# Row maxima of four heads in one VectorE instruction, and the last row sums inverted on ScalarE by ln and exp

**Profile.** One profiled execution on the slowest core, in us unless ns is written; L12 is line 12 of the kernel. 1 busy time (PEld: TensorE's weight loads), 2 busy tenths in 40 slices (PEclk: granted clock), 3 DMA queues, 4 the chain that ended last, 5 costly groups with the idle time before them and its releaser, 6 DMA issues.

```text
span 8183.3 us, 224930 instructions
## 1 busy us (share of the span) xinstructions
PE 6823.9 (83%) x99744; PEld 4218.3 (52%) x99744; DVE 5119.6 (63%) x6512; ACT 3254.2 (40%) x4736; POOL 2495.9 (31%) x1738
## 2 busy tenths in 40 slices
PE   7879999999987679999999986767676888888886
PEld 2236666666652246666666655555443444444444
DVE  7878898999964468888888862232222444444431
ACT  7855556666641045555665540000011222222231
POOL 0036566666531246566665530000000000000000
PEclk8889999999997789999999995555676777777786
DMA  0011111111110011111111110000001000000001
GB/s 15 1 36 45 41 46 41 48 49 42 48 45 0 0 44 42 44 45 46 44 45 46 40 30 0 0 0 0 0 15 42 1 1 1 1 1 1 1 11 46
DMA packets 85141, 205.20 MB, mean 25 GB/s; under 512 B 17424, under 2 KB 42256, under 8 KB 81936
## 3 DMA queue, kind: packets, MB, share of 16 engines
q1 hardware_dynamic: 84240, 191.50, 7.9%
HBM read 64.56 MB, written 1.05 MB: 8 GB/s over the span
## 4 chain that ended last, share of the span: by engine, by line
PE 71%; DVE 13%; issue 7%; ACT 6%; POOL 1%; DMA 1%; DVEq 0%; POOLq 0%; SPq 0%; ACTq 0%
PE ps L692 12%; PE ps L740 8%; PE ps L789 4%; PE ps L1441 4%; PE ps L709 4%; PE ps L755 3%; PE ps L1725 3%; PE ps L1755 3%; PE ps L799 2%; PE ps L778 2%; PE ps L1774 2%; PE ps L723 2%; PE ps L2114 1%; PE ps L2144 1%; DVE g_rec L1536 1%
## 5 line engine op out<-in xcount | busy, mean ns | idle before, releaser
L648 POOL TENSOR_TENSOR b_sp<-b_raw,b_tab 128x512 f32<-128x512 f32 x768 | 1176.8, 1554 | 148.7 <-ACT b_raw L830 142.7
L692 PE MATMUL ps<-b_wqkv,b_xs 128*128 128x512 f32 x2304 | 1141.0, 618 | 20.7 <-DMA b_xs<-b_y 10.2
L740 PE MATMUL ps<-b_vp,b_pt 32*32 32x64 f32 x24576 | 731.2, 216 | 33.0 <-issue 23.6
L740 PE MATMUL ps<-b_v,b_pt 32*32 32x64 f32 x24576 | 724.5, 214 | 39.5 <-issue 39.5
L654 POOL TENSOR_TENSOR b_a<-b_a,b_inv 128x1024 f32<-128x1024 f32 x192 | 490.5, 2555 | 798.9 <-DVE b_a L1009 798.9
L740 PEld LDWEIGHTS ps<-b_vp,b_pt 32*32 32x32 f32 x24576 | 554.3, 105 | 332.4 <-issue 328.3
L1070 POOL COPY g_ws<-g_w 128x384 f32 x16 | 8.1, 509 | 2283.1 <-DVE resid L1555 2281.6
L1817 ACT ACTIVATE g_pr<-ps 128x512 f32<-128x512 f32 x704 | 366.4, 601 | 837.6 <-PE ps L1755 772.2
L942 DVE TENSOR_TENSOR b_a<-b_raw,b_tab 128x1024 f32<-128x1024 f32 x384 | 610.7, 1590 | 87.9 <-ACT b_raw L830 85.8
L692 PEld LDWEIGHTS ps<-b_wqkv,b_xs 128*128 128x128 f32 x2304 | 410.9, 192 | 438.4 <-issue 396.1
L830 ACT COPY b_raw<-ps 128x1024 f32<-128x1024 f32 x384 | 389.0, 1013 | 576.6 <-PE ps L692 575.1
(11 more groups left out here) (316 smaller groups left out, 13171.3 us busy)
## 6 DMA issues: line engine op xcount, KB each, us to landing
b_vp<-b_v SPq DMA_DIRECT2D x192, 384.0 KB, 3.5
b_vp<-b_v SPq DMA_DIRECT2D x192, 128.0 KB, 3.4
m_w<-in_wexp SPq DMA_DIRECT2D x32, 578.0 KB, 4.5
b_wqkv<-in_watt SPq DMA_DIRECT2D x12, 1536.0 KB, 7.7
b_xs<-b_y SPq DMA_DIRECT2D x384, 32.0 KB, 2.8
f_x<-b_y SPq DMA_DIRECT2D x96, 128.0 KB
b_wf<-in_wffn SPq DMA_DIRECT2D x12, 537.5 KB, 4.7
b_wo<-in_watt SPq DMA_DIRECT2D x12, 512.0 KB, 4.9
```

The source lines that it names most:

```text
L648: m = nc.gpsimd.tensor_tensor(out[:, :, c, :], raw[:, :, 1 - c, :], sin, ALU.mult)
L692: m = nc.tensor.matmul(bank(k, at[name] + n), xs[:, :], k.b.wqkv[:, INNER * part + 512 * n:INNER * part + 512 * n + 512], start=True, stop ...
L740: m = nc.tensor.matmul(k.ps[rows, BANK * t.pv + 64 * head:BANK * t.pv + 64 * head + 64], pt[rows, head % 2, head // 2 % 4, c, :], v[rows, ...
```

**Old kernel.**

- time, median of 3 runs: 8191.63 us (8183.7 to 8195.05)
- profiled execution: time, span: 8185.19 us, 8183.3 us
- mean granted TensorE clock: 0.841
- busy: PE, DVE, ACT, POOL: 6823.9, 5119.6, 3254.2, 2495.9 us
- chain that ended last: PE 71%, DVE 13%, issue 7%, ACT 6%
- stage G, its 8 turns: from about 6363 us on; first maximum 6366.6, last reciprocal 7865.1 us

**Reference program.**

```python
# stage G, 16 heads, DH = 8, WIN = 128, DIL = 4; B and S are read from x: 2 and 1024
s_loc = jnp.einsum('bnihd,bnjhd->bnhij', qw, kw) * scale      # windows of 128 tokens
o_loc = jnp.einsum('bnhij,bnjhd->bnihd', softmax(s_loc), vw)
s_dil = jnp.einsum('bighd,bjghd->bghij', qd, kd) * scale      # every fourth token
o_dil = jnp.einsum('bghij,bjghd->bighd', softmax(s_dil), vd)
s_glb = jnp.einsum('bihd,bjhd->bhij', q, k) * scale           # all 1024 tokens
o_glb = jnp.einsum('bhij,bjhd->bihd', softmax(s_glb), v)
return (o_loc + o_dil + o_glb) * (1.0 / 3.0) @ w_out
# stage E: y = L @ (P @ (N @ v)), L and N softmaxes against 64 landmarks, P an iterated inverse
```

**Patch.** In stage G a unit of the maxima is now four heads over one bank each, instead of one head over two banks: for each tile of 128 queries two units, one for each half of the keys, then four units for the dilated kind. One `tensor_reduce` takes the maxima of all four heads (128x2048 for the global kind); the two halves go to `mcs[0]` and `kn` and are joined by one small `tensor_tensor` at the end. The local maxima are one reduction of 128x512 for each tile instead of four of 128x128, the dilated ones two of 128x1024 for each residue instead of four of 128x512. The matmuls have the same shapes and number in another order, four heads after each other; two units are in flight, four banks each.

At the end of each turn of E and of G (its third kind), ScalarE takes ln and then exp(-x) of the row sums in halves of 512 columns, in place of VectorE's reciprocal of 128x1024, and VectorE multiplies (and in G adds) in halves. The first two kinds of G keep the reciprocal.

```diff
+def inverse_scalar(act, k, n, first, p):
+    nc, s = k.nc, k.s
+    for c in range(NCH):
+        act.wait_ge(s.g_bc, n * NCH + c + 1)
+        nc.scalar.activation(k.g.rec[:, CH * c:CH * c + CH], bank(k, first + c), ACT.Ln).then_inc(s.g_norm, 1)
+    for c in range(NCH):
+        act.wait_ge(s.g_norm, p + (c + 1))
+        half = k.g.rec[:, CH * c:CH * c + CH]
+        nc.scalar.activation(half, half, ACT.Exp, scale=-1.0).then_inc(s.g_norm, 1)
+
+def last_vector(dve, k, p, add=None):
+    nc, s = k.nc, k.s
+    for c in range(NCH):
+        half = slice(CH * c, CH * c + CH)
+        dve.wait_ge(s.g_norm, p + (NCH + c + 1))
+        out = k.g.acc if add is None else k.g.t
+        i = nc.vector.tensor_tensor(out[:, half], k.g.y[:, half], k.g.rec[:, half], ALU.mult)
+        if add is not None:
+            i.then_inc(s.g_own, 1)
+            dve.wait_ge(s.g_own, add + c)
+            acc = k.g.acc[:, :].rearrange("p (m r) -> p r m", r=DIL)[:, 2 * c:2 * c + 2, :]
+            i = nc.vector.tensor_tensor(acc, acc, k.g.t[:, half].rearrange("p (r m) -> p r m", r=2), ALU.add)
+    i.then_inc(s.g_acc, 1)
...
@@ nystrom_scalar (E), and the same after the third kind in mixed_scalar (G)
             results_scalar(act, k, a.first_norm + it, 4, a.first_pv + (it + 1) * 4)
+            inverse_scalar(act, k, a.first_norm + it, 4, a.first_inv + it * 2 * NCH)
@@ nystrom_vector (E)
-            results_vector(dve, k, a.first_norm + it, 4)
+            last_vector(dve, k, a.first_inv + it * 2 * NCH)
@@ mixed_tensor (G)
-            for n in range(0, MAXIMA, 2):
-                if n >= 4:
-                    hold(pe, k, s.g_max, it * MAXIMA + n - 2)
-                for c in range(2):
-                    for j2 in range(2):
-                        j = (n + j2) % GH
-                        to = maxima_bank(n + j2)
-                        if n < TILES * GH:
-                            t = n // GH
-                            i = nc.tensor.matmul(bank(k, to + c), k.g.q[headrows(j), 128 * t:128 * t + 128],
-                                                 k.g.kk[headrows(j), CH * c:CH * c + CH], start=True, stop=True)
...
-                        if c == 1:
-                            i.then_inc(s.g_smax, 1)
-            hold(pe, k, s.g_max, (it + 1) * MAXIMA)
+            for n in range(MAXIMA):
+                if n >= 2:
+                    hold(pe, k, s.g_max, it * REDUCED + reduced(n - 2))
+                maxima_tensor(k, n, GH * (n % 2))
+            hold(pe, k, s.g_max, (it + 1) * REDUCED)
...
-MAXIMA = TILES * GH + DIL * GH
+TOPS = TILES * NCH
+MAXIMA = TOPS + DIL
+REDUCED = MAXIMA + 1
+
+def maxima_tensor(k, n, to):
+    nc = k.nc
+    if n < TOPS:
+        t, c = n // NCH, n % NCH
+        for j in range(GH):
+            i = nc.tensor.matmul(bank(k, to + j), k.g.q[headrows(j), 128 * t:128 * t + 128],
+                                 k.g.kk[headrows(j), CH * c:CH * c + CH], start=True, stop=True)
+    else:
+        for half in range(2):
+            for j in range(GH):
+                i = nc.tensor.matmul(k.ps[:, BANK * (to + j) + 256 * half:BANK * (to + j) + 256 * half + 256],
+                                     strided(k.g.q, headrows(j), n - TOPS, 128 * half, 128),
+                                     strided(k.g.kk, headrows(j), n - TOPS, 0, 256), start=True, stop=True)
+    i.then_inc(k.s.g_smax, 1)
+
+def tops(ap, first, n):
+    return ap.rearrange("p (u w) -> p u w", w=HP)[:, first:first + n, SUMROW]
+
+def maxima_vector(k, n, at):
+    nc = k.nc
+    heads = bank(k, at, GH).rearrange("p (j n) -> p j n", j=GH)
+    if n < TOPS:
+        t, c = n // NCH, n % NCH
+        out = k.g.kn[:, GH * t:GH * t + GH] if c else tops(k.g.mcs[0][:, :], GH * t, GH)
+        i = nc.vector.tensor_reduce(out, heads, AX.X, ALU.max)
+        if t // 4 == c:
+            own = LOCAL * (t % 4)
+            i = nc.vector.tensor_reduce(tops(k.g.mcs[1][:, :], GH * t, GH), heads[:, :, own:own + LOCAL], AX.X, ALU.max)
+    else:
+        for half in range(2):
+            i = nc.vector.tensor_reduce(tops(k.g.mcs[2][:, :], GH * (2 * (n - TOPS) + half), GH),
+                                        heads[:, :, 256 * half:256 * half + 256], AX.X, ALU.max)
+    i.then_inc(k.s.g_max, 1)
@@ mixed_vector (G)
-            for n in range(TILES * GH):
-                t, j = n // GH, n % GH
-                col = 128 * t + HP * j + SUMROW
+            for n in range(MAXIMA):
                 dve.wait_ge(s.g_smax, it * MAXIMA + n + 1)
-                nc.vector.tensor_reduce(k.g.mcs[0][:, col:col + 1], bank(k, maxima_bank(n), 2), AX.X, ALU.max)
-                own = BANK * maxima_bank(n) + LOCAL * t
-                nc.vector.tensor_reduce(k.g.mcs[1][:, col:col + 1], k.ps[:, own:own + LOCAL], AX.X, ALU.max).then_inc(s.g_max, 1)
...
+                maxima_vector(k, n, GH * (n % 2))
+                if n == TOPS:
+                    dve.wait_ge(s.g_max, it * REDUCED + reduced(TOPS - 1))
+                    both = tops(k.g.mcs[0][:, :], 0, TILES * GH)
+                    nc.vector.tensor_tensor(both, both, k.g.kn[:, 0:TILES * GH], ALU.max).then_inc(s.g_max, 1)
...
-            for kind in range(3):
+            for kind in range(2):
                 n = a.first_norm + it * 3 + kind
-                results_vector(dve, k, n, RESULT_BANK[kind], add=it * 2 + kind if kind else None, regroup=(kind == 2))
+                results_vector(dve, k, n, RESULT_BANK[kind], a.first_inv + it * (2 + 2 * NCH) + kind + 1, add=it * 3 + 1 if kind else None)
+            last_vector(dve, k, a.first_inv + it * (2 + 2 * NCH) + 2, it * 3 + 2)
             project_vector(dve, k, a.first_proj + it, b, 1.0 / 3.0)
```

More of the change, by code:

```diff
@@ L1529, in results_scalar, with results_vector @@
         nc.scalar.copy(k.g.y[:, CH * c:CH * c + CH], bank(k, first + c)).then_inc(s.g_y, 1)
-def results_vector(dve, k, n, first, add=None, regroup=False):
+def inverse_scalar(act, k, n, first, p):
[20 more added lines that the diff above has]
+    i.then_inc(s.g_acc, 1)
+def results_vector(dve, k, n, first, norm, add=None):
     nc, s = k.nc, k.s
@@ L1536, in results_vector @@
     nc.vector.reciprocal(k.g.rec[:, :], bank(k, first, 2)).then_inc(s.g_norm, 1)
-    dve.wait_ge(s.g_norm, n + 1)
+    dve.wait_ge(s.g_norm, norm)
     out = k.g.acc if add is None else k.g.t
@@ L1542, in results_vector @@
         dve.wait_ge(s.g_own, add)
[L1543 to L1546, removed]
+        i = nc.vector.tensor_tensor(k.g.acc[:, :], k.g.acc[:, :], k.g.t[:, :], ALU.add)
     i.then_inc(s.g_acc, 1)
@@ L1789, in mixed_tensor, with reduced @@
                 results_tensor(pe, k, a.first_norm + it * 3 + kind, RESULT_BANK[kind], a.first_proj + it if kind == 2 else None)
-MAXIMA = TILES * GH + DIL * GH
-def maxima_bank(n):
-    return 4 * ((n // 2) % 2) + 2 * (n % 2)
+TOPS = TILES * NCH
+MAXIMA = TOPS + DIL
+REDUCED = MAXIMA + 1
+def reduced(n):
+    return n + 1 if n <= TOPS else n + 2
+def maxima_tensor(k, n, to):
[29 more added lines that the diff above has]
+    i.then_inc(k.s.g_max, 1)
 def mixed_scalar(act, k, a):
@@ L1818, in mixed_scalar @@
                 results_scalar(act, k, a.first_norm + it * 3 + kind, RESULT_BANK[kind], a.first_pv + first + len(units))
+            inverse_scalar(act, k, a.first_norm + it * 3 + 2, RESULT_BANK[2], a.first_inv + it * (2 + 2 * NCH) + 2)
 def mixed_vector(dve, k, a):
@@ L2272, in plan @@
     n = Kit()
-    n.ln = n.group = n.m = n.experts = n.maxed = n.norm = n.pv = n.proj = 0
+    n.ln = n.group = n.m = n.experts = n.maxed = n.norm = n.inv = n.pv = n.proj = 0
     n.loaded, n.pads = FIRST_LOADS * 16, 1
@@ L2302, in plan @@
             steps.append(bundle(kind=stage, gi=n.group * B * GROUPS, before=before, after=after, loaded=n.loaded, pads=n.pads,
-                                         first_max=n.maxed, first_norm=n.norm, first_pv=n.pv, first_proj=n.proj))
+                                         first_max=n.maxed, first_norm=n.norm, first_inv=n.inv, first_pv=n.pv, first_proj=n.proj))
             kinds, pv = {"E": (1, 4), "G": (3, MIX)}[stage]
@@ L2306, in plan @@
             n.norm += kinds * B * GROUPS
+            n.inv += (kinds - 1 + 2 * NCH) * B * GROUPS
             n.pv += pv * B * GROUPS
```

**After the run.** Change in run time: -2.8%.

| | before | after |
|---|---|---|
| time, median of 3 runs | 8191.63 us | 7957.49 us (7953.97 to 7960.74) |
| ratio, 95% interval | | 0.9715 (0.9696 to 0.9734) |
| span of the profiled execution | 8183.3 us | 7952.2 us |
| mean turn of stage E, of stage G (8 each) | 138.0, 190.8 us | 130.7, 168.8 us |
| G: first maxima matmul to first transpose matmul | 69.3 us | 52.3 us |

The last four lines are means over the 8 turns of each stage in the two traces. A turn runs from the start of GpSimd's copy into `g_ws` to the end of the last addition into `resid`; the other stretches run between the starts of the instructions named, and `y` is ScalarE's copy of a result that is not yet divided by its row sums. They account for all of it: 8 x 7.3 + 8 x 22.0 = 234 us, the difference of the medians. A turn of G lost 17.0 us in the maxima and 5.2 us at its end.

What follows compares the result with a forecast made beforehand. TensorE at the lower clock was taken to bound G's maxima. Savings of 104 us there and 80 us at the ends of turns gave 8192 - 184 = 8008 us, predicted as 8005 us, range 7930 to 8065.

Steps and rivals of the forecast that it cites:

- What bound the maxima before: Maxima of G: TensorE at the lower clock, not VectorE, sets the period of 6.68 us for four units.
- Four heads overlap more: Maxima of G: a block of 8 matmuls, four heads in a row, takes 2.1 to 2.3 us at half clock.
- what the maxima give: Maxima of G: 5.4 us a query tile instead of 6.68; 13 us a turn, 104 us over 8 turns.
- The reduction of 128x2048: Maxima of G, VectorE: one reduction over four heads estimated at 2.29 us, with the matmul block under it.
- the dilated part and the earlier first reduction: Maxima of G: together some 3 us a turn, beyond 10 us from the query tiles.
- The ends of the turns: Ends of E and G: ln and exp in halves, overlapped, save 5 us in each of 16 turns, 80 us.
- The clock in the maxima: Maxima and transposes of G: four row groups might keep the clock high, some 60 to 80 us more.
- The strongest way to a slower kernel: Maxima of G: no overlap gained, 3.3 us units alternate with 2.3 us reductions; 2 us more a tile, 8240 us.

**Why the prediction was right in direction and range, and 47 us too small.**

The larger part of the 234 us, 8 x 17.0 = 136 us by the turns, comes from the maxima, and its cause is the order of the matmuls. With that order, a VectorE instruction for every bank and the ends of the turns as before, the kernel was 98 us faster (ratio 0.9880, 0.9860 to 0.9900); with one VectorE instruction over four banks but the old order it was not faster (0.9995, 0.9984 to 1.0006); with both it was 140 us faster (0.9829). The other part, some 98 us by the turns, comes from ln and exp on ScalarE at the ends of the turns, which alone gave 114 us (0.9861, 0.9845 to 0.9877).

**What bound the maxima before.** The prediction said that TensorE at the lower clock set the pace, with VectorE waiting for it. The length of the matmuls at 1.2 GHz did count, but the form is inexact: a loop through both engines set the pace. Nor was VectorE's idle time of 121.9 us in five turns all of that kind, as the prediction read it: 5 x 15.5 = 77.5 us of it are waits for the first unit of a turn, and the other 44 us are waits of 1.27 us inside the maxima. The kernel before has this on VectorE, on TensorE and on its weight loads:

```profile
7130.38 1.23 DVE L1832 TENSOR_REDUCE g_mcs<-ps 128x1 f32<-128x1024 f32 x1 [15.50 <-PE ps L1725]
...
7146.40 1.23 DVE L1832 TENSOR_REDUCE g_mcs<-ps 128x1 f32<-128x1024 f32 x1 [1.27 <-PE ps L1725]
...
7148.87 0.28 DVE L1834 TENSOR_REDUCE g_mcs<-ps 128x1 f32<-128x128 f32 x1
```

```profile
7142.62 6.45 PE L1725 MATMUL ps<-g_k,g_q 32*128 32x512 f32 x16 [0.24 <-DVE g_mcs L1834]
```

```profile
7145.25 0.53 PEld L1725 LDWEIGHTS ps<-g_k,g_q 32*128 32x128 f32 x4 [0.42 <-issue]
...
7147.12 0.37 PEld L1725 LDWEIGHTS ps<-g_k,g_q 32*128 32x128 f32 x2 [0.48 <-issue]
7149.27 0.53 PEld L1725 LDWEIGHTS ps<-g_k,g_q 32*128 32x128 f32 x4 [1.78 <-issue]
```

The period is the loop of one buffer of four banks, which holds a pair (two heads): 3.78 us from the pair's first matmul (7142.62) to its first reduction (7146.40), 2.75 us until VectorE is done with both heads (7149.15), 0.15 us until the next pair in these banks starts at 7149.30; together 6.68 us, in which the other buffer makes its loop too. The other pair starts inside it, at 7145.25, and then TensorE loads no weights from 7147.5 to 7149.27, while VectorE is idle for 1.27 us: both wait for the loop. A slightly shorter VectorE part moves it little, 6.60 us with one instruction for each pair. A shorter block of matmuls breaks it.

**Four heads overlap more.** Forecast 2.1 to 2.3 us for a block of 8 instructions at the lower clock, estimated from 1.14 us at the higher; it took 2.09 us. The old pair, 8 instructions too (two heads, two halves of the keys each), took 3.78 us until its first reduction could start. One instruction of full height and the same width takes 3.78 / 4 = 0.95 us at 1.2 GHz (the projection of a turn); the old pair lasted as long as the four instructions of one head one after another, the new block little more than the two of one head. At 2.4 GHz the block of 8 takes 1.14 us, and 4 instructions of full height take 1.98 us (the row sums of a turn), so the block is 8 x 0.495 / 1.14 = 3.5 times faster than one instruction after another. The Trainium skill, "TensorE: Matmul & The Clock Gate", Part 3, says that matmuls in different row groups of 32 run concurrently, and gives a speedup of 3.07 times for four of them at 512 columns. The trace agrees with the first; the 3.5 times measured here is more than the page's figure and is what counts for this kernel.

**The step that was mis-sized: what the maxima give.** The terms of the forecast added up to 184 us (8008 us, given as 8005), 50 us short of the measured 234, and 32 of the 50 are here: 13 us a turn were forecast and 17.0 came. The reduction of 128x2048 was put at 2.29 us and took 2.28 to 2.29. But the forecast counted lengths and some waits to 5.4 us for a tile of 128 queries, in place of 6.68, 10 us a turn. A tile took 5.1 us, since a block of 2.09 us fits under a reduction even at 1.2 GHz, and consecutive reductions overlap by about 0.1 us. From the first reduction to the first dilated one a turn took 52.1 us before and 40.7 us after (means of 8 turns), 11.4 us less; it is not 8 x (6.68 - 5.1) = 12.6 us, as the matmuls of the first tile before ran at the higher clock (16 instructions in 2.02 us, against 6.44). The larger miss was in the dilated part and the earlier first reduction, put at some 3 us together. The dilated part alone gave 5.0 us (15.2 before, 10.2 after, from its first reduction to the first transpose): VectorE went on at 2.36 us for four heads where the old order took 3.63 us for four units. The first reduction came 2.0 us behind the first matmul in every turn before, and after it 1.2 us in six turns and 2.0 us or more in two, on average 0.6 us earlier.

**The ends of the turns.** Forecast 5 us a turn. From ScalarE's first copy of the last result to the first projection matmul it was 5.2 us in G and 5.4 us in E. The main cause is the length of ScalarE's pair of instructions, 0.60 and 0.62 us for a half where VectorE's reciprocal needs 3.36: ln and exp at full width alone gained 81 us (0.9901, 0.9881 to 0.9921). Halving by itself gained nothing that can be told from noise (two reciprocals of half width, 0.9993, 0.9984 to 1.0003), but on top of ln and exp it brought the gain from 81 to 114 us. The Trainium skill, "ScalarE: Activation LUTs", What it computes, recommends VectorE's reciprocal over ScalarE's own `Reciprocal`, for accuracy. The change does not use that function but ln and exp(-x); no run here shows how accurate either is.

**What the sum lacked.** In E a turn lost 7.3 us, not 5; that is the other 18 of the 50 us. The end itself took 5.4 us less, and the four projection matmuls behind it 1.98 us in place of 3.65 on average (3.78 in the turn shown); the forecast had no term for them. TensorE had waited 7.9 us for the reciprocal before; the wait is 2.5 us now. The windows of the kernel before, of the last part of that wait and of the projection:

```profile
5048.00:5051.97 3.97, 0.00 (x0) 0.00 (x0) 3.89 (x2) 0.00 (x0) 0.00 (x0) 0.65 0.00 0
5051.97:5055.76 3.79, 3.78 (x4) 1.17 (x4) 0.69 (x1) 0.00 (x0) 0.00 (x0) 0.50 0.00 0
```

and of the kernel after:

```profile
5048.40:5050.90 2.50, 0.00 (x0) 0.00 (x0) 1.29 (x2) 1.63 (x3) 0.00 (x0) 1.00 0.00 0
5050.90:5052.90 2.00, 1.98 (x4) 0.68 (x4) 0.69 (x1) 0.00 (x0) 0.00 (x0) 1.00 0.00 0
```

The granted clock fell to 1.2 GHz in the long wait and not in the short one; that is 1.7 us for each of 8 turns, 13 us of the 18. With the wait between the two (27.7 / 8 = 3.5 us, ln and exp at full width) the matmuls took 23.8 / 8 = 3.0 us, with the long wait kept (58.5 / 8 = 7.3 us, the reciprocal in halves) 29.9 / 8 = 3.7 us. In G the wait fell only from 9.9 to 4.7 us, and its projection still takes 3.7 us on average (3.78 before). These runs change the wait along with the instructions ahead of it; that the wait itself is the cause is the likeliest reading of the four cases and was not isolated further.

**The clock in the maxima.** The prediction widened its range for a clock that stays high through the maxima and the transposes, worth 60 to 80 us more; it worked that figure out from no row. The clock rose only from 0.56 to 0.67 on average over the global maxima of one turn, alternating between its two levels, and the transposes kept their time (14.2 us before, 13.9 after, from their first matmul to the first score). Since a block at 1.2 GHz fits under VectorE's reduction anyway, a higher clock could have given little in the maxima.

**The strongest way to a slower kernel**, four heads without overlap at the lower clock, did not come: 2.09 us for a block, not 3.3. Its price was also too low by its own terms. A block of 3.3 us that alternates with a reduction of 2.3 us makes 11.2 us for the two blocks of a tile, 4.5 us more than 6.68 and not 2.

**What to carry to other kernels.**

With two buffers between two engines that are both below full, look for the loop of one buffer: first matmul to last end, plus the reduction, plus the handover (here 3.78 + 2.75 + 0.15 us). Small matmuls in different row groups were best issued with all four groups in turn, with the unit of the buffer chosen to fit that order; fewer instructions on the other engine gained nothing until this was done. At the end of a serial turn, take the slow instruction (VectorE's reciprocal, 6.4 ns a column here) to an engine that does it in two fast ones, and look at what the shorter wait gives to the matmuls behind it.

**What was not expected of the hardware.**

- Behind a TensorE wait of 2.5 us the projection ran at 2.4 GHz, behind waits of 7.9 us in E and 4.7 us in G at 1.2 GHz for the most part (3.65 and 3.7 us on average); behind one of 3.5 us it took 3.0 us, between the 1.98 and 3.78 us of the two levels.
- In the maxima after, blocks of the same 8 instructions took 1.14 or 2.09 us from one to the next, with the granted clock at 1.00 and 0.50, while the pace of VectorE hardly moved.
- A reduction over four PSUM banks into four strided columns runs at the speed of one bank: 2.286 us for 128x2048 against 0.68 us for 128x512, 1.04 to 1.05 ns for each further column.
